# Expert products as three rounded products of parts and remainders, an expert taken in two halves of its contraction

### Which function is being tuned?

```python
x = x + tanh(g_xattn[0]) * L0_xattn(layernorm(x), ctx)   # attention with 16 heads, then relu(out @ W1 + b1) @ W2 + b2
x = x + tanh(g_ffn[0]) * L0_ffn(layernorm(x), ...)       # normalizes over all 16 batches, picks experts by keys
x = x + tanh(g_xattn[1]) * L1_xattn(layernorm(x), ctx)   # attention with 8 heads
mid = jnp.einsum('amh,ehn->aemn', x, w1)                 # L1_ffn, 16 experts, contraction over n of 512
out = jnp.einsum('aemn,enh->amh', mid, w2)
x = x + tanh(g_ffn[1]) * out
```

### What does the change do?

Each loaded expert is split into a rounded part and a remainder in a new tile `eparts` (room for one expert): ScalarE writes the rounded part, GpSimd subtracts. A product is then three rounded products (part by part, part by remainder, remainder by part), summed in PSUM. The two halves of an expert are now halves of the contraction, not of the output rows: each half makes both blocks of 128 rows, so it fills a whole bank and VectorE adds 512 columns. Half 1 of a host step's expert is split in that step, half 0 of the next expert in the same step. The load of expert e now waits for the remainders of expert e-2. The two late experts stay plain.

```diff
+        eparts = sb1("eparts", [128, 2, 2, 2, 2, D], F32R)
...
+        def expert_halves(b):
+
+            n = HOSTS.index(b) if b in HOSTS else -1 if b == -1 else None
+            if n is None:
+                return []
+            return [(e, i) for e, i in ((n, 1), (n + 1, 0)) if 0 <= e < len(HOSTS)]
+
+        def raw_half(e, i):
+            return [m[:, e % 2, 2 * i:2 * i + 2, :] for m in (e1, e2)]
...
                     if e >= 2:
-                        bk, n = ring("prod1", HOSTS[e - 2])
-                        sp.wait_ge(ring_full[bk], n + 1)
+                        sp.wait_ge(e_lo, 4 * (e - 1))
...
+                def expert_lo(e, i):
+
+                    pool.wait_ge(e_hi, 2 * (2 * e + i + 1))
+                    for k, raw in enumerate(raw_half(e, i)):
+                        nc.gpsimd.tensor_tensor(eparts[:, i, k, 1], raw, eparts[:, i, k, 0].bitcast(F32), ALU.subtract).then_inc(e_lo, 1)
...
                         bias_residual(b + 2)
+                    for e, i in expert_halves(b):
+                        if i == 1:
+                            expert_lo(e, i)
                     if finish:
                         root2(b - 1)
...
                         nc.gpsimd.tensor_tensor(xsum[:], xsum[:], xl[:, 1, :], ALU.add).then_inc(xsum_done, 1)
+                    for e, i in expert_halves(b):
+                        if i == 0:
+                            expert_lo(e, i)
                     if prepare:
                         split_lo(pool, b + 3, ctx_hi, ctx_lo)
...
+                def expert_hi(e, i):
+
+                    act.wait_ge(e_loaded[e % 2], 32 * (e // 2) + 32)
+                    if e >= 1:
+                        bk, n = ring(f"prod{i}", HOSTS[e - 1])
+                        act.wait_ge(ring_full[bk], n + 1)
+                    for k, raw in enumerate(raw_half(e, i)):
+                        nc.scalar.activation(eparts[:, i, k, 0], raw, ACT.Identity).then_inc(e_hi, 1)
...
                         drain_tail("oT", t, oT[:, 0:2, :], bank(7, 2, S))
+                    for e, i in expert_halves(b):
+                        if i == 1:
+                            expert_hi(e, i)
                     if project:
                         drain_values(b + 2, 0)
...
                         round_keys(b + 2, 1)
+                    for e, i in expert_halves(b):
+                        if i == 0:
+                            expert_hi(e, i)
                     if finish:
                         act.wait_ge(xl2_ready, t + 1)
                         nc.scalar.activation(xh[:], xl[:, 1, :], ACT.Copy, scale=0.5).then_inc(xh_ready, 1)
...
-                    if b == HOSTS[0]:
-                        nc.vector.tensor_copy(prod[:, i, :], bank(bk, D)).then_inc(ring_free[bk], 1)
+                    if i == 1:
+                        before, m = ring("prod0", b)
+                        dve.wait_ge(ring_free[before], m + 1)
+                    if b == HOSTS[0] and i == 0:
+                        nc.vector.tensor_copy(prod[:], bank(bk, 2, D)).then_inc(ring_free[bk], 1)
                     else:
-                        nc.vector.tensor_tensor(prod[:, i, :], bank(bk, D), prod[:, i, :], ALU.add).then_inc(ring_free[bk], 1)
+                        nc.vector.tensor_tensor(prod[:], bank(bk, 2, D), prod[:], ALU.add).then_inc(ring_free[bk], 1)
...
-                def expert_product(b, mo):
-
-                    bk, n = ring(f"prod{mo}", b)
-                    e = HOSTS.index(b)
-                    if mo == 0:
-                        pe.wait_ge(e_loaded[e % 2], 32 * (e // 2) + 32)
+                def expert_product(b, i):
+
+                    bk, n = ring(f"prod{i}", b)
+                    pe.wait_ge(e_lo, 2 * (2 * HOSTS.index(b) + i + 1))
                     need(pe, ring_free[bk], n)
-                    for k in range(4):
-                        last = nc.tensor.matmul(bank(bk, D), e1[:, e % 2, k, 128 * mo:128 * mo + 128], e2[:, e % 2, k, :],
-                                                start=k == 0, stop=k == 3)
+                    terms = [(k, p, r) for k in range(2) for p, r in ((0, 0), (0, 1), (1, 0))]
+                    for mo in range(2):
+                        for k, p, r in terms:
+                            last = nc.tensor.matmul(bank(bk, 2, D)[:, mo, :], eparts[:, i, 0, p, k, 128 * mo:128 * mo + 128],
+                                                    eparts[:, i, 1, r, k, :], start=(k, p, r) == terms[0], stop=(k, p, r) == terms[-1])
                     last.then_inc(ring_full[bk], 1)
...
-    nc = _bacc.Bacc("TRN2", target_bir_lowering=False, num_devices=CORES)
+    nc = _bacc.Bacc("TRN2", target_bir_lowering=False, num_devices=CORES, dynamic_dma_scratch_size=1024)
```

More of the change, by code:

```diff
@@ L137, in program @@
         b1_full = sem("b1_full"); b1_ready = sem("b1_ready")
-        xown_ready = sem("xown_ready")
+        xown_ready = sem("xown_ready"); e_hi = sem("e_hi"); e_lo = sem("e_lo")
         biased = sem("biased"); parts_hi = sem("parts_hi"); parts_ready = sem("parts_ready")
```

### What does the profiler show before the change?

The page is one execution under the profiler, slowest core; times in us unless marked ns, Lnnn a source line. Parts: engine busy times, 40 slices in busy tenths (PEclk is TensorE's granted clock), DMA queues, the critical chain, the costliest instruction groups (busy, mean ns, idle before and its releaser), DMA issues. The chain is left out here.

```text
span 499.6 us, 10353 instructions; the slowest of 8 cores (488.8 to 499.6 us)
## 1 busy us (share of the span) xinstructions
PE 425.9 (85%) x4023; PEld 361.4 (72%) x4023; DVE 320.7 (64%) x661; ACT 207.2 (41%) x444; POOL 127.7 (26%) x208
## 2 busy tenths in 40 slices
PE   0646389998999999999999899999997988877884
PEld 0635278887888888888888788887876757755662
DVE  6254457787787787588778778777513336896331
ACT  2231153654744636266364573562542132304430
POOL 8760112232321322223222232230101104311000
PEclk9957579999999999599999999999989985789996
DMA  4999917556456475524647655547402050000000
GB/s 110 279 177 196 206 43 212 148 140 183 115 124 158 109 219 146 136 71 108 177 108 201 165 130 134 156 116 193 151 6 80 0 190 2 0 1 1 0 10 8
DMA packets 47756, 58.80 MB, mean 118 GB/s; under 512 B 8844, under 2 KB 42332, under 8 KB 47708
## 3 DMA queue, kind: packets, MB, share of 16 engines
q1 hardware_dynamic: 47708, 58.14, 46.0%
HBM read 30.28 MB, written 0.20 MB: 61 GB/s over the span
## 5 line engine op out<-in xcount | busy, mean ns | idle before, releaser
L620 DVE TENSOR_REDUCE mx<-psum 100x4 f32<-100x1444 f32 x64 | 106.0, 1656 | 24.3 <-PE psum L791 24.3
L489 ACT ACTIVATE prob<-psum 128x800 f32<-128x800 f32 x96 | 75.6, 844 | 25.6 <-PE psum L812 25.5
L812 PE MATMUL psum<-qstack,kstack 128*128 128x200 f32 x384 | 58.9, 291 | 2.7 <-ACT prob L489 1.4
L812 PEld LDWEIGHTS psum<-qstack,kstack 128*128 128x128 f32 x384 | 51.4, 196 | 7.1 <-ACT prob L489 4.8
L855 PE MATMUL psum<-e 128*128 128x256 f32 x224 | 54.6, 387 | 0.3 <-DVE klo L595 0.3
L745 PE MATMUL psum<-wctx,cparts 128*128 128x256 f32 (+1 forms) x255 | 48.6, 325 | 0.0
L228 DVE SCALAR_TENSOR_TENSOR cparts<-cparts,negupper,ctx 128x362 fp32r<-128x362 f32 x18 | 23.5, 1305 | 36.7 <-ACT cparts L218 32.8
L855 PEld LDWEIGHTS psum<-e 128*128 128x128 f32 x224 | 40.9, 192 | 7.0 <-issue 1.9
L791 PE MATMUL psum<-khi,qhi 32*100 32x362 f32 x256 | 27.7, 423 | 20.9 <-DVE mx L620 20.9
L745 PE MATMUL psum<-cparts,wctx 128*128 128x362 f32 x180 | 41.1, 364 | 0.7 <-DVE klo L595 0.7
L745 PEld LDWEIGHTS psum<-wctx,cparts 128*128 128x128 f32 x255 | 39.1, 209 | 1.1
(11 more groups left out here) (230 smaller groups left out, 719.0 us busy)
## 6 DMA issues: line engine op xcount, KB each, us to landing
kstack<-khi SPq DMA_DIRECT2D x128, 90.5 KB, 3.6
e<-in_w1T SPq DMA_DIRECT2D x16, 512.0 KB, 3.8
e<-in_w SPq DMA_DIRECT2D x16, 512.0 KB, 6.4
ctx<-in_ctxT SPq DMA_DIRECT2D x18, 361.0 KB, 3.9
qstack<-qhi SPq DMA_DIRECT2D x128, 50.0 KB, 2.0
kstack<-klo SPq DMA_DIRECT2D x64, 90.5 KB, 3.5
qstack<-qlo SPq DMA_DIRECT2D x64, 50.0 KB, 2.0
xs<-in_x SPq DMA_DIRECT2D x1, 1400.0 KB
```

The lines of the kernel that those rows point to most:

```text
L489: nc.scalar.activation(prob[:, mc, 8 * h:8 * h + 8, :].rearrange("p (g j) s -> p g (j s)", g=2), psum[:, 2 * h:2 * h + 2, 0:4 * S], ACT.Ex ...
L620: nc.vector.reduce_max(mx[:, 8 * c + a:8 * c + 8:2], psum[0:S, 0:4, 0:M], AX.X).then_inc(quad_free, 1)
L812: last = nc.tensor.matmul(bank(2 * h + q // 2, 4 * S)[:, 2 * S * (q % 2):2 * S * (q % 2) + 2 * S], kstack[:, b % 2, h, q, chunk[mc]], qsta ...
```

### How long did it take before?

| what | value |
|---|---|
| median of the timed runs | 501.64 us |
| profiled execution: its time / span of its slowest core | 501.36 us / 499.6 us |
| cores | 488.8 to 499.6 us, granted clock 0.918 to 0.938 |
| PE busy, PEld busy | 425.9 us (85%), 361.4 us (72%) |
| DVE, ACT, POOL busy | 320.7 us (64%), 207.2 us (41%), 127.7 us (26%) |
| 100 to 120 us: PE, DVE, ACT, POOL busy | 18.89, 15.84, 11.16, 5.74 us of 20 |
| 350 to 500 us: PE, ACT busy | 102.57, 45.91 us of 150 |
| POOL remainder of the context, 128x362 (L223) | 980 ns each |
| DVE addition of an expert product, 128x256 (L642) | 421 ns each |
| DVE addition of the gram matrix, 128x512 (L731) | 677 ns each |

### What was expected?

TensorE was taken to bound the steps that host an expert. 501.6 + 3.5 (products) + 12.5 (roundings) + 1 (additions) + 2 (start) = 520.6 us, taken as 516 because some stalls overlap; 80% between 502 and 527.

### Faster or slower?

Change in run time: +3.5%.

The kernel takes 521.36 us as the median of 5 runs (516.14 to 525.05), beside 502.65 us of 5 runs of the kernel before: 1.0347 times as long, 95% interval 1.0308 to 1.0385, so some 17 us slower. Ratios here are of runs in which no die ran at a lowered clock, which is why a median of all runs can lie above what its ratio says. In the profiled execution the cores' spans are 509.0 to 518.1 us, 512.2 on average, against 488.8 to 499.6 us, 495.5 on average.

The account below looks back on a forecast made before the run.

Parts of the forecast that it names:

- +0.9 us a step, +12.5 us: Two ScalarE roundings ahead of normed rows and last exponentials put 1.25 us into the chain, some 0.3 covered: +12.5 us.
- already waits 0.19 us: TensorE's wait for the remainder made from the normed rows, read before the change, taken as sign that ScalarE delays show.
- mostly keeps off the path: GpSimd, a quarter busy, subtracts four tiles per expert at about 1.3 us each; no term of its own per step.
- +0.25 us for each of 14 experts: TensorE's products: 16 records, 3.12 us, become 24 rounded matmuls, 3.36 us, per expert; +3.5 us in all.
- the forecast's own way to a faster kernel: Rounded matmuls at 0.11 to 0.12 us save 0.4 us per expert, ScalarE's delay hides: 496 us; faster by over 0.5%: 0.14.
- 1 us in all: VectorE adds 512 columns, not 256, ahead of the attention output: 0.68 against 0.41 us, +0.27 a step, part hidden.
- +2 us: At product 0, a rounding and a subtraction, 1.25 + 2.7 us, follow the load; some 2 us of them show.

### Why was the prediction right in its number and wrong in its main step?

The forecast was 516 us with a range of 502 to 527 and slower as the likeliest; 521.4 us was measured. Direction and range held, but the reason given for most of the loss did not.

A step here is the time from TensorE's transposes of one batch's attention output to those of the next, 15 in all; a host step is one that has an expert's product in it. Of steps 1 to 13, ten are host steps (3, 7 and 11 are not). Their sums below take for each step the least of the eight cores, which leaves falls of the clock out.

- **Main cause, missed.** The time went into the two steps in which the pipeline drains, 14 and 15. In step 14 the second half product stands early in TensorE's order, and its parts could only be begun when TensorE had arrived: 4.0 us of standing still for GpSimd on every core, with the granted clock falling to 0.50. The step took 27.6 us instead of 20.6; the next one 23.2 instead of 19.6, since the roundings stood ahead of the exponentials (a wait of 2.19 us instead of 1.16 on core 4, and again a fall of the clock). Together that is 10.6 of the 16.7 us by which the mean core's span grew. With the parts of just these two halves made at the end of the step before, and the rest of the change untouched, the two steps took 20.2 and 19.9 us and the kernel 1.0124 times the time before instead of 1.0347. The prediction priced an average step and multiplied it by the number of steps; in step 14 the kernel places the second half product ahead of the third set of scores, and not at the end of the step as elsewhere.
- **The step that failed: "+0.9 us a step, +12.5 us" for ScalarE's roundings.** They were to delay the rounding of the normed rows and the exponentials, since TensorE "already waits 0.19 us" for the remainder of those rows. That wait was read in step 7, which hosts no expert; in host steps the kernel before has none. After the change TensorE waits 0.48 us there, but with the subtractions left out almost whole and the roundings kept this wait is gone again: the roundings never caused it. They do cost something: with them left out too, steps 1 to 13 fell from 260.1 to 256.3 us, 3.8 us or 0.4 for each of ten host steps, and steps 14 and 15 by 2.9 and 1.3 us. In steps 1 to 13 TensorE lost the time at the start of a step, in waits for VectorE's maxima, gram addition and attention output (together 3.4 us more than without roundings), not for the rows. How the roundings reach those was not tried.
- **GpSimd "mostly keeps off the path": wrong twice.** It ends the 4.0 us wait of step 14, and its subtractions cost 3.1 us in steps 1 to 13 (263.2 against 260.1 us without most of them). While they run, VectorE's operations on SBUF stretch: the remainder of the rows takes 1085 instead of 423 ns on average, a cast of 16 columns 692 instead of 165. In one step the remainder of the rows and the operation behind it ran beside a pair of subtractions from 275.83 to 278.56 us, and they ended at 277.40 and 278.70 us. The Trainium skill, in SBUF — State Buffer, section "SBUF: two separate sides", says that GpSimd shares a pair of ports with VectorE's operations that have two inputs from SBUF or run in a two-port mode, and that whichever starts first holds the pair for its whole instruction while the other is blocked. By that rule a short operation of VectorE lasts until GpSimd's ends, which agrees: a cast begun at 269.89 us ended at 270.75 us, GpSimd's pair at 270.72 us.
- **Products, "+0.25 us for each of 14 experts": wrong in sign.** Twelve rounded matmuls took 1.44 us, 0.12 us each, where 0.14 was assumed. The old half was put at 1.56 us, from its start to the start of the next group; its eight records start 0.216 us apart, so it cost about 1.73 us. Each half became about 0.3 us cheaper, 0.6 us an expert, more even than the 0.4 us that the forecast's own way to a faster kernel counted on.
- **VectorE's wider additions, "1 us in all": too little.** TensorE's waits for the attention output, which comes behind an addition, sum over steps 1 to 13 to 3.7 us before the change, 6.6 after it, and 6.9 with nearly all splitting left out. That is 3 us of the 6 us that the twenty cheaper half products in these steps give back. With nearly all splitting left out, steps 1 to 13 took 256.3 us, 2.6 us less than before the change.
- **The start, "+2 us": the wait is there, its cost is not.** Ahead of the first product TensorE waits 2.6 to 5.6 us for the remainders, by core, against at most 1.5 us before; but the first transposes came at 78.0 us instead of 78.6, so the wait cost nothing by then.
- **Sum.** Steps 1 to 13: -2.6 for products and additions, +3.8 for roundings, +3.1 for subtractions, so +4.3 us (the subtractions were left out first, the roundings after them; in the other order the shares could differ). Steps 14 and 15: +10.6. Start: -0.6. The end, after step 15: +2.3, of which the cause is open; it was 116.9 and 116.6 us in the kernels with the parts made early, 116.7 in the full change and 114.3 before, but single cores differ by more than the difference in either kernel (112.9 to 117.8 us before). That the number came out near 521 is luck, two errors that met: a cost of every step, overrated, stood in for a cost of two steps that was not seen.

How much of the 27.6 us of step 14 is the slow clock was not tried by itself, but the cores tell much of it. Without the wait the step took 20.2 us, and the clock stayed at 1.00 on all eight cores of both kernels without it. With a wait of 1.06 us (nearly all splitting left out) it fell on one core of eight, with 1.90 us on six, with 4.02 us on eight. The two cores that kept the full clock through the 1.90 us took 22.9 us, 0.7 more than the wait explains. If that holds for 4.02 us too, the step would take some 24.9 us at the full clock, and about 2.7 us of the mean are the clock's (an estimate; single cores took 25.8 to 29.8 us).

### What carries over to other kernels?

When work is put in front of a product, find the steps in which that product stands at another place, in the fill and the drain of the pipeline above all, and ask for each when its input can be made at the earliest; an average step does not show it. Making an operand one step sooner in the order of the engines that prepare it cost nothing in the other steps here and removed both the wait and the slow clock behind it. And when a wait is taken from a trace as the base of an estimate, check that its step has the work that the change touches. Before work goes to GpSimd because it has room, look at which VectorE operations on SBUF run beside it and who waits for those.

### What did the runs show of the hardware?

- TensorE's granted clock was 1.00 up to a wait of 4.02 us, fell during it to 0.50, the lower of its two levels of 1.2 and 2.4 GHz, and stayed there behind it; a group of twelve matmuls took 2.86 us there and 1.5 at the full clock. With a wait of 1.90 us it fell on six of eight cores. Before the change it fell on four of eight in step 15, which has a wait of 1.16 us (the step took 20.45 instead of 18.81 us). The Trainium skill, in TensorE: Matmul & The Clock Gate, section "What's actually happening", puts it that "the default state is throttled, and activity releases the throttle"; the trace agrees.
- A plain float matmul of 128x128 by 256 columns leaves two records, started 0.216 us apart, so it costs 0.43 us; a rounded one costs 0.12 us. Three rounded products in place of a plain one, 0.36 us, are therefore cheaper on TensorE, before their parts are paid for. The first record of a group behind plain matmuls started 0.03 us after the last plain one and was followed 0.31 us later: the start of the next group alone makes a plain group look too cheap and the next too dear.
- GpSimd's subtraction of 128x512 from SBUF took 1.28 us and ScalarE's rounding of the same 0.62 us. Beside the first, VectorE's operations on SBUF take longer, and no wait of VectorE in the profile tells it, only the duration of its operations. One with an input from PSUM did not stretch: the remainder of the keys (`klo`) took 0.59 us beside such a pair, and 0.60 us in the kernel before.
